# Weighing the experts' rows on ScalarE and VectorE, tile by tile, in place of four wide products on GpSimd

## The chip, the core and the metric

The kernel runs on one core of one Trainium2 chip. The core has five engines with a queue of instructions each: TensorE (matrix products, shown as PE), VectorE (DVE), ScalarE (ACT), GpSimd (POOL) and SyncE (SP), which here only issues DMAs. They run beside each other and wait for each other by semaphores. The metric is the device time of one execution in microseconds. The kernel before took 278.6 us, the median of 3 runs (278.25 to 279.1).

## The reference, cut to what matters

The input is `x`, 4 sequences of 512 tokens with 128 features. Each token is normalised, and two branches are computed of it and added to `x`:

```
xn = layernorm(x)
a  = attn_block(xn)       # windowed attention, 16 heads; a gated state-space scan; an MLP of 128-512-128 with gelu
f  = expert_block(xn)     # 8 experts, top 2
return x + a + f

# expert_block, per token
logits = router(xhat);  w, selected = top_k(logits, 2);  w = softmax(w)
eo[e]    = gelu(xn_e @ w1[e] + b1[e]) @ w2[e] + b2[e]     # 128-512-128
combined = w[0] * eo[selected[0]] + w[1] * eo[selected[1]]
f = (combined - mean) * rsqrt(var + eps) * out_ln_w + out_ln_b
```

The change is about the line `combined`, and about when the mean and variance of it are taken.

## The kernel before, in words

A tile is 128 tokens (one for each partition) by 128 features; there are T = 16 tiles, four for each of the NB = 4 sequences. Each engine's program walks over the four sequences (`attend(b, ...)`) and has twelve points in each (`beside(n)`). At these points a table, PLAN, says how many steps of the expert part are put in: 39 blocks of 128 rows, each gathered from DRAM, taken through one expert and scattered back to DRAM by GpSimd's indirect DMAs. The order on each engine is thus written out by hand. All 39 blocks are done by the time that the last sequence's attention starts.

Then SyncE loads the experts' rows back in token order into `rowsk[:, k, t, :]` (in the space of `pk`, the experts' weights, which the trace calls it by), with k the first or second choice and t the tile. `gw[:, k, t]` holds the softmax weight of the choice for each token. What follows, all in the last sequence (b = 3) and behind it:

- GpSimd multiplies the rows by their weights (`weigh(h, k)`, line 527, instruction of line 530), in four instructions of eight tiles: half h of the tiles, choice k. Three stand at point 4 (behind the last attention block), the fourth at point 6, behind the small power of line 456 that the second layernorm needs.
- VectorE has `combine(h)` (line 1197) at points 8 and 9: it adds the two weighted choices of a half in one instruction (line 1209), takes statistics of the eight tiles (line 1211) and a short chain of small instructions (lines 933 to 935, 1216 to 1219) that ends with the variance.
- GpSimd raises that to the power -0.5 (line 549) and multiplies it with the negated mean (line 551).
- ScalarE normalises the eight tiles of a half, one instruction each (line 688), VectorE multiplies by `out_ln_w` (`shape`, line 1224) and adds the attention branch (`out`, line 1230), SyncE stores.

The attention branch of sequence 3 runs through the same stretch: VectorE's gate product (line 1142), the sum x2 (1144), its statistics (1147 to 1154), GpSimd's power (456), four normalisations into `hh`, shown as oT (1161), TensorE's transposes (853), ScalarE's copy hT (641), and the MLP: first layer (873), gelu (653), second layer (880). The third sequence's MLP (`mlp(b - 1)`) stands between; its sum is line 1180. ScalarE's gelu needs another function table than the exponentials of the attention; `warm(ACT.Gelu, ...)` at line 633 has it loaded early, by one small instruction (line 596).

Of the kernel before, what the change touches and what calls it, by code (L numbers as in the profile page):

```python
# [7 lines left out]
ALU = mybir.AluOpType  # L8
ACT = mybir.ActivationFunctionType
# [7 lines left out]
P = 128  # L17
D = 128
NB, SEQ = 4, 512
T = NB * SEQ // P  # L20
# [6 lines left out]
E, FF, K = 8, 512, 2  # L27
# [85 lines left out]
def program(nc, x_d, const_d, vec_d, row_d, wqkv_d, wo_d, wug_d, bw_d, cw_d, m1_d, m2_d,  # L113
# [5 lines left out]
    with ctx:  # L119
# [6 lines left out]
        def sem(name):  # L126
            return ctx.enter_context(nc.semaphore(name))
# [150 lines left out]
        nmr3_ready = sem("nmr3_ready")  # L278
        act_norm3 = sem("act_norm3")
        shaped3 = sem("shaped3")  # L280
        pool_weigh = sem("pool_weigh")
        gates = sem("gates")
        logit_read = sem("logit_read")
        pe_logit = sem("pe_logit")
# [130 lines left out]
        def _(pool):  # L415
# [108 lines left out]
                        gather(t)  # L524
                    pool.wait_ge(oid_ready, 1)

            def weigh(h, k):
                own = slice(h * T // 2, (h + 1) * T // 2)
                row = rowsk[:, k, own, :]
                pool.tensor_tensor(row, row, gw[:, k, own].unsqueeze(2).to_broadcast([P, T // 2, D]), ALU.mult  # L530
                                   ).then_inc(pool_weigh, 1)

            def end(n):
                if n == 4:
                    for b in range(NB):
                        pool.wait_ge(gathered[b], 16 * K)
                    pool.wait_ge(gates, 3)
                    weigh(0, 0)
                    weigh(0, 1)
                    weigh(1, 0)  # L540
                if n == 6:
                    weigh(1, 1)

            sequences(attend, step, start=start, end=end)

            for h in range(2):
                own = slice(h * T // 2, (h + 1) * T // 2)
# [7 lines left out]
        def _(act):  # L555
# [45 lines left out]
            def attend(b, beside):  # L601
                act.wait_ge(pe_q, b + 1)
                act.activation(qT[:, :], GA[:, :], ACT.Identity, scale=float(DH) ** -0.5).then_inc(act_q, 1)
                act.wait_ge(pe_k, b + 1)
                act.wait_ge(dve_kx, b + 1)
                need(act, act_kx, b)
                act.activation(kT[:, :], GB[:, :], ACT.Identity).then_inc(act_k, 1)
                beside(0)
                act.wait_ge(pe_drive, b + 1)
                act.wait_ge(dve_scan, b + 1)  # L610
                act.activation(drive[:, :], GC[:, :], ACT.Identity, bias=vec[:, V_BU:V_BU + 1]).then_inc(act_drive, 1)
                act.wait_ge(act_k, b + 1)
                act.wait_ge(pe_scores, NCH * b + NCH)
                mine = spread(b)[1]
                for i, (m, g) in enumerate(mine):
                    ins = act.activation(kx[:, m, g, W:], kT[:, :], ACT.Identity,  # L616
                                         scale=const[:, C_HEAD + 4 * g + m:C_HEAD + 4 * g + m + 1])
                    if i == len(mine) - 3:
                        beside(1)
                ins.then_inc(act_kx, 1)  # L620
                beside(2)
                act.wait_ge(pe_gate, b + 2)
                act.activation(gate[:, :], GB[:, :], ACT.Tanh, scale=0.5).then_inc(act_gate, 1)
                beside(3)
                warm(ACT.Exp, 2 * b)
                for c in range(NCH):
                    act.wait_ge(dve_sub, NCH * b + c + 3)

                    act.wait_ge(dve_pT, NCH * b + c + 1)
                    act.activation(pr[:, c % 2, :], sc[:, c % 2, :], ACT.Exp).then_inc(act_exp, 1)  # L630
                act.wait_ge(pe_y, b + 1)
                act.activation(yS[:, :], GA[:, :], ACT.Identity).then_inc(act_y, 1)
                warm(ACT.Gelu, 2 * b + 1)
                for n in range(4, 6):
                    beside(n)
                if b:
                    mlp(b - 1, [GA, GB, GA, GB])
                for n in range(6, 9):
                    beside(n)
                act.wait_ge(pe_hT, b + 1)  # L640
                act.activation(hT[:, :], GC[:, :], ACT.Identity, scale=vec[:, V_G2:V_G2 + 1],
                               bias=vec[:, V_B2:V_B2 + 1]).then_inc(act_hT, 1)
                beside(9)
                if b == NB - 1:
                    mlp(b, [GA, GB, GC, GA])
                for n in range(10, STEPS):
                    beside(n)

            def mlp(b, banks):
                need(act, pe_mlp2, b)  # L650
# [273 lines left out]
        def _(v):  # L924
# [270 lines left out]
            HT2 = T // 2  # L1195

            def combine(h):
                n = [h * 8]
                tiles = range(h * HT2, (h + 1) * HT2)

                def link3(ins):
                    n[0] += 1
                    ins.then_inc(comb_chain, 1)
                    v.wait_ge(comb_chain, n[0])

                v.wait_ge(pool_weigh, 2 * h + 2)
                own = slice(h * HT2, (h + 1) * HT2)
                mine = ln3[:, h, :, :]
                link3(tt(comb[:, own, :], rowsk[:, 0, own, :], rowsk[:, 1, own, :], ALU.add))
                for t in tiles:  # L1210
                    ins = v.bn_stats(st3[:, t % HT2, :], comb[:, t, :])
                link3(ins)
                moments(st3[:, 0:HT2, :], mine, comb_chain)
# [17 lines left out]

            def end(n):

                if n == 8:
                    combine(0)
                if n == 9:
                    combine(1)

            sequences(attend, step, start=start, end=end)
            shape(0)  # L1240
# [43 lines left out]
```

## Time and profile before

| | us |
|---|---|
| median of 3 runs | 278.6 (278.25 to 279.1) |
| the profiled execution | 277.38 |
| its span, first to last instruction | 275.6 |
| busy in the span: TensorE | 201.6 |
| VectorE | 187.0 |
| GpSimd | 157.8 |
| ScalarE | 142.2 |

The page's times and the trace's are of the profiled execution, which was shorter than the median by 1.2 us; its span leaves out 1.8 us of start and end. Busy shares tell little here, since each stretch has another limit. The stretch of the change is the last 38 us, from the end of the last attention block (238 us) on.

### The profile page before, as it was taken

Reading aid. Unit: us, or ns where it says so; the run is one execution under the profiler, and the core shown is the slowest. Engines: PE = TensorE matmul, PEld = TensorE weight load, DVE = VectorE, ACT = ScalarE, POOL = GpSimd, SP = SyncE. Lnnn points to the kernel's source line nnn. Section 1 sums busy time; section 2 is a strip of 40 time slices with the busy share of each in tenths; the row PEclk is TensorE's granted clock in tenths of the full one; section 3 lists DMA queues with packets and bytes.
Section 4 is the critical chain, followed back from the end, with each engine's and each line's share of the span. In section 5 each row is a group of like instructions: output and inputs, shape, how many; then the busy total and the mean of one; then the engine's idle time right before and its main releaser. Section 6 shows DMA issues by size and latency. Waiting matters only on the chain.

```text
span 275.6 us, 5998 instructions
## 1 busy us (share of the span) xinstructions
PE 201.6 (73%) x2151; PEld 150.9 (55%) x2151; DVE 187.0 (68%) x500; ACT 142.2 (52%) x349; POOL 157.8 (57%) x147
## 2 busy tenths in 40 slices
PE   0045502785999998678999997879999958686840
PEld 0032301243999886337699684366997934346440
DVE  3995899997275159796622379976235299788954
ACT  1059550128576888234647794255477832421481
POOL 1530063886277778876656777875542437884330
PEclk9999975797599999997999999979999999889795
DMA  6637002930168987400656976005565007300005
GB/s 201 203 98 208 0 0 92 337 149 5 30 189 267 387 282 191 156 2 10 194 161 188 299 213 207 4 12 174 148 206 195 19 31 222 86 2 1 0 9 143
DMA packets 23023, 36.65 MB, mean 133 GB/s; under 512 B 2833, under 2 KB 16402, under 8 KB 22994
## 3 DMA queue, kind: packets, MB, share of 16 engines
q1 hardware_dynamic: 20498, 31.15, 36.3%
q0 software_dynamic: 2496, 5.12, 6.6%
q8 instruction: 17, 0.28, 0.4%
q14 instruction: 12, 0.10, 0.2%
HBM read 30.56 MB, written 5.70 MB: 132 GB/s over the span
## 4 chain that ended last, share of the span: by engine, by line
DVE 38%; PE 36%; POOL 11%; issue 7%; ACT 3%; DMA 2%; SPq 1%; POOLq 0%; ACTq 0%; DVEq 0%
PE S L897 10%; PE EO L908 10%; DVE smax L1111 4%; DVE sc L1116 4%; POOL expert_rows L504 4%; POOL xg L497 4%; DVE S L1109 3%; DVE pS L1122 3%; PE OV L880 3%; DVE pT L1036 2%; POOL pT L465 2%; DMA x<-in_x 2%; PE XT L889 1%; PE GA L873 1%; PE GB L873 1%
## 5 line engine op out<-in xcount | busy, mean ns | idle before, releaser
L504 POOL DMA_INDIRECT expert_rows<-eo,oid x39 | 43.7, 1121 | 34.5 <-DVE eo L1187 28.4
L497 POOL DMA_INDIRECT xg<-token_rows,gid x39 | 41.3, 1060 | 22.0 <-PE XT L889 10.0
L663 ACT ACTIVATE heT<-S,pk 128x128 f32<-128x128 f32 x156 | 44.6, 375 | 10.8 <-PE S L897 10.3
L465 POOL TENSOR_TENSOR pT<-pS,const 128x512 f32<-128x512 f32 x32 | 40.5, 1275 | 10.0 <-DVE pS L1122 9.9
L1187 DVE TENSOR_TENSOR eo<-EO,pk 128x128 f32<-128x128 f32 x39 | 11.3, 291 | 50.8 <-PE EO L908 45.9
L897 PE MATMUL S<-xeT,pk 128*128 128x128 f32 x312 | 44.7, 290 | 0.0
L807 PE MATMUL S<-kx,qT 128*32 128x256 f32 x512 | 34.8, 397 | 12.0 <-DVE sc L1116 6.8
L908 PE MATMUL EO<-pk,heT 128*128 128x128 f32 x312 | 43.0, 282 | 0.7 <-DVE eo L1187 0.7
L897 PEld LDWEIGHTS S<-xeT,pk 128*128 128x128 f32 x312 | 41.2, 206 | 1.6 <-issue 1.4
L630 ACT ACTIVATE pr<-sc 128x256 f32<-128x256 f32 x32 | 13.4, 418 | 54.1 <-DVE sc L1116 54.1
L908 PEld LDWEIGHTS EO<-pk,heT 128*128 128x128 f32 x312 | 39.6, 199 | 1.1 <-ACT heT L663 0.6
L807 PEld LDWEIGHTS S<-kx,qT 128*32 128x32 f32 x512 | 15.0, 113 | 23.6 <-DVE sc L1116 11.1
L673 ACT ACTIVATE xeT<-XT,pk 128x128 f32<-128x128 f32 x39 | 18.1, 464 | 17.8 <-PE XT L889 16.0
L771 PE MATMUL OV<-pT,vx 128*32 128x64 f32 (+1 forms) x512 | 15.1, 243 | 12.9 <-POOL pT L465 12.5
L771 PEld LDWEIGHTS OV<-pT,vx 128*32 128x32 f32 x512 | 9.9, 122 | 26.0 <-POOL pT L465 25.8
L1080 DVE TENSOR_SCALAR kx<-kT,const 128x512 f32<-128x512 f32 x39 | 16.3, 486 | 0.0
L616 ACT ACTIVATE kx<-kT,const 128x512 f32<-128x512 f32 x25 | 16.2, 716 | 0.0
L517 POOL TENSOR_TENSOR pT<-pT,valf 128x1248 f16<-128x1248 f16 x1 | 4.2, 4188 | 19.8 <-DVE pT L1032 19.8
L880 PEld LDWEIGHTS OV<-m,gT 128*128 128x128 f32 x128 | 14.9, 192 | 0.8 <-issue 0.7
L880 PE MATMUL OV<-m,gT 128*128 128x128 f32 x128 | 14.9, 275 | 0.0
L1111 DVE TENSOR_REDUCE smax<-S 128x8 f32<-128x256 f32 x32 | 13.6, 424 | 1.1
L1116 DVE TENSOR_TENSOR sc<-S,smax 128x256 f32<-128x256 f32 x32 | 13.6, 424 | 1.1
(185 smaller groups left out, 352.3 us busy)
## 6 DMA issues: line engine op xcount, KB each, us to landing
pk<-in_pk SPq DMA_DIRECT2D x39, 579.0 KB, 5.3
token_rows<-xhat SPq DMA_DIRECT2D x8, 256.0 KB, 3.6
pk<-expert_rows SPq DMA_DIRECT2D x8, 256.0 KB, 4.8
x<-in_x SPq DMA_DIRECT2D x4, 256.0 KB, 3.8
xg<-token_rows,gid POOLq DMA_INDIRECT x39, 4.9
expert_rows<-eo,oid POOLq DMA_INDIRECT x39, 4.6
m<-in_m SPq DMA_DIRECT2D x2, 256.0 KB, 3.5
out<-comb SPq DMA_DIRECT2D x1, 512.0 KB, 3.2
```

What stands on the lines that cost most here:

```text
L465: pool.tensor_tensor(pT[:, k, :, :, :].rearrange("p a g s q -> p (a g) s q"), pS[:, k, :, :].rearrange("p a g q -> p (a g) q").unsqueeze(2 ...
L497: pool.indirect_dma_start(xg[:, u, :], None, xh_d, bass.IndirectOffsetOnAxis(ap=gid[:, t:t + 1], axis=0)).then_inc(row_in[u], 16)
L504: pool.indirect_dma_start(es_d, bass.IndirectOffsetOnAxis(ap=oid[:, t:t + 1], axis=0), eo[:, u, :], None).then_inc(row_out[u], 16)
L663: ins = act.activation(heT[:, u, c * P:(c + 1) * P], S[u][:, c * P:(c + 1) * P], ACT.Gelu, bias=pk[:, b1 + c:b1 + c + 1])
L673: act.activation(xeT[:, u, :], XT[:, 0:P], ACT.Identity, scale=pk[:, w + K_EW:w + K_EW + 1], bias=pk[:, w + K_EB:w + K_EB + 1]).then_inc(a ...
L771: last = mm(OV[g * W:(g + 1) * W, kb * W:(kb + n) * W], vx[:, kb, g * W:(g + 1) * W], rhs, start=first, stop=(kb == NBLK - 1), skip_group_ ...
L807: last = mm(S[c % 2][m * W:(m + 1) * W, k * 256:(k + 1) * 256], qT[:, j * W:(j + 1) * W], kx[:, m, :, j * W:(j + 2) * W], start=True, stop ...
L880: last = mm(OV[:, t * P:(t + 1) * P], gT[:, c, t * P:(t + 1) * P], m2[:, c, :], start=False, stop=(c == FC - 1), skip_group_check=True)
L897: last = mm(S[u][:, c * P:(c + 1) * P], pk[:, w + c * P:w + (c + 1) * P], xeT[:, u, :], start=True, stop=True)
L908: last = mm(EO[:, 0:P], heT[:, u, c * P:(c + 1) * P], pk[:, w + c * P:w + (c + 1) * P], start=(c == 0), stop=(c == FC - 1))
L1111: v.tensor_reduce(smax[:, c % 2, :], own, AX_X, ALU.max).then_inc(dve_max, 1)
L1116: tt(sc[:, c % 2, :].rearrange("p (u k) -> p u k", u=8), own, smax[:, c % 2, :].unsqueeze(2).to_broadcast([P, 8, W]), ALU.subtract).then_i ...
```

## The change

ScalarE multiplies the rows of the first choice by their weights, one instruction for each of the 16 tiles, right behind the last attention block and ahead of the load of the gelu table. VectorE then computes `rowsk1 * gw1 + rowsk0` in one instruction for each tile. `combine` is cut in two: `combine(0)` at point 6, ahead of the four normalisations of the attention branch, `statistics(0)` at point 7, `combine(1)` at point 8, `statistics(1)` at point 9. GpSimd has no wide product left.

```diff
@@ gpsimd
-            def weigh(h, k):
-                own = slice(h * T // 2, (h + 1) * T // 2)
-                row = rowsk[:, k, own, :]
-                pool.tensor_tensor(row, row, gw[:, k, own].unsqueeze(2).to_broadcast([P, T // 2, D]), ALU.mult
-                                   ).then_inc(pool_weigh, 1)
-
-            def end(n):
-                if n == 4:
-                    for b in range(NB):
-                        pool.wait_ge(gathered[b], 16 * K)
-                    pool.wait_ge(gates, 3)
-                    weigh(0, 0)
-                    weigh(0, 1)
-                    weigh(1, 0)
-                if n == 6:
-                    weigh(1, 1)
-
-            sequences(attend, step, start=start, end=end)
+            sequences(attend, step, start=start)
@@ scalar
                 act.activation(yS[:, :], GA[:, :], ACT.Identity).then_inc(act_y, 1)
+                if b == NB - 1:
+                    for h in range(2):
+                        weigh(h)
                 warm(ACT.Gelu, 2 * b + 1)
...
+            def weigh(h):
+                act.wait_ge(gates, 3)
+                for b in range(h * NB // 2, (h + 1) * NB // 2):
+                    act.wait_ge(gathered[b], 16 * K)
+                for t in range(h * T // 2, (h + 1) * T // 2):
+                    ins = act.activation(rowsk[:, 0, t, :], rowsk[:, 0, t, :], ACT.Identity, scale=gw[:, 0, t:t + 1])
+                ins.then_inc(act_weigh, 1)
@@ vector
             def combine(h):
-                n = [h * 8]
-                tiles = range(h * HT2, (h + 1) * HT2)
+                v.wait_ge(act_weigh, h + 1)
+                for t in range(h * HT2, (h + 1) * HT2):
+                    ins = stt(comb[:, t, :], rowsk[:, 1, t, :], gw[:, 1, t:t + 1], rowsk[:, 0, t, :], ALU.mult, ALU.add)
+                ins.then_inc(comb_chain, 1)
+
+            def statistics(h):
+                n = [h * 8 + 1]
+                mine = ln3[:, h, :, :]
...
-                v.wait_ge(pool_weigh, 2 * h + 2)
-                own = slice(h * HT2, (h + 1) * HT2)
-                mine = ln3[:, h, :, :]
-                link3(tt(comb[:, own, :], rowsk[:, 0, own, :], rowsk[:, 1, own, :], ALU.add))
-                for t in tiles:
+                v.wait_ge(comb_chain, n[0])
+                for t in range(h * HT2, (h + 1) * HT2):
                     ins = v.bn_stats(st3[:, t % HT2, :], comb[:, t, :])
                 link3(ins)
...
             def end(n):
 
+                if n == 6:
+                    combine(0)
+                if n == 7:
+                    statistics(0)
                 if n == 8:
-                    combine(0)
+                    combine(1)
                 if n == 9:
-                    combine(1)
+                    statistics(1)
```

How the order on the engines moves: on VectorE, between the last variance of the attention branch (`ln`) and the statistics of the first half (`st<-comb`), the kernel before has the normalisations (`oT<-x,ln`), the third sequence's sum (`xhat`) and the wide add (`comb<-pk`, where `pk` is the space of the experts' rows):

```order
L1154 TENSOR_SCALAR ln<-ln 128x4 [waits dve_chain]
L1161 TENSOR_SCALAR oT<-x,ln 128x128 [waits rstd_ready]
L1161 TENSOR_SCALAR oT<-x,ln 128x128 x3
L1180 TENSOR_TENSOR xhat<-OV,mix 128x512 [waits xh_out2,pe_mlp2]
L1209 TENSOR_TENSOR comb<-pk 128x1024 [waits pool_weigh]
L1211 BN_STATS st<-comb 128x6 [waits comb_chain]
L1211 BN_STATS st<-comb 128x6 x7
```

And the changed kernel, in its own line numbers (1194 is the multiply-add, 1155 the normalisation, 1208 the statistics):

```order
L1148 TENSOR_SCALAR ln<-ln 128x4 [waits dve_chain]
L1194 SCALAR_TENSOR_TENSOR comb<-pk,gw 128x128 [waits act_weigh]
L1194 SCALAR_TENSOR_TENSOR comb<-pk,gw 128x128 x7
L1155 TENSOR_SCALAR oT<-x,ln 128x128 [waits rstd_ready]
L1155 TENSOR_SCALAR oT<-x,ln 128x128 x3
L1208 BN_STATS st<-comb 128x6 [waits comb_chain]
L1208 BN_STATS st<-comb 128x6 x7
```

Eight multiply-adds stand where VectorE had only the wait for `rstd_ready` (GpSimd's power), and the statistics of the first half come ahead of the third sequence's sum.

On ScalarE, from the last attention block to the first gelu of the third sequence's MLP, the kernel before has:

```order
L630 ACTIVATE pr<-sc 128x256 [waits dve_pT,dve_sub] x8
L632 ACTIVATE yS<-GA 128x512 [waits pe_y]
L596 ACT_TABLE_LOAD
L596 ACTIVATE spare<-const 128x1 [waits act_warm]
L653 ACTIVATE gT<-GA,vec 128x512 [waits pe_mlp1,pe_mlp2]
L653 ACTIVATE gT<-GB,vec 128x512 [waits pe_mlp1]
```

And the changed kernel at the same place:

```order
L613 ACTIVATE pr<-sc 128x256 [waits dve_pT,dve_sub] x8
L615 ACTIVATE yS<-GA 128x512 [waits pe_y]
L640 ACTIVATE pk<-pk,gw 128x128 [waits gathered1,gathered0,gates]
L640 ACTIVATE pk<-pk,gw 128x128 x7
L640 ACTIVATE pk<-pk,gw 128x128 [waits gathered3,gathered2,gates]
L640 ACTIVATE pk<-pk,gw 128x128 x7
L579 ACT_TABLE_LOAD
L579 ACTIVATE spare<-const 128x1 [waits act_warm]
L647 ACTIVATE gT<-GA,vec 128x512 [waits pe_mlp1,pe_mlp2]
L647 ACTIVATE gT<-GB,vec 128x512 [waits pe_mlp1]
```

Sixteen scalings are now ahead of the table load and of the gelus.

## Rows read from the trace of the kernel before

**Rows 1.** The page: the span, and the chain's shares by engine.
```profile
span 275.6 us, 5998 instructions
DVE 38%; PE 36%; POOL 11%; issue 7%; ACT 3%; DMA 2%; SPq 1%; POOLq 0%; ACTq 0%; DVEq 0%
```

**Rows 2.** Chain of waits, 200 to 276 us: start, us, what.
```profile
245.38 2.22 DVE mix L1142
...
251.56 1.81 issue
```

**Rows 3.** VectorE's timeline: start, us, engine, line, operation, tiles, [idle before it].
```profile
250.20 0.17 DVE L1154 TENSOR_SCALAR ln<-ln 128x4 f32<-128x4 f32 x1
251.52 2.70 DVE L1161 TENSOR_SCALAR oT<-x,ln 128x128 f32<-128x128 f32 x4 [1.15 <-POOL ln L456]
...
255.98 1.64 DVE L1211 BATCH_NORM_STATS2 st<-comb 128x6 f32<-128x128 f32 x8
...
263.36 0.17 DVE L1219 TENSOR_SCALAR ln<-ln 128x8 f32<-128x8 f32 x1
265.02 1.23 DVE L1224 TENSOR_TENSOR comb<-comb,ow 128x1024 f32<-128x1024 f32 x1 [1.49 <-ACT comb L688]
...
269.56 1.23 DVE L1224 TENSOR_TENSOR comb<-comb,ow 128x1024 f32<-128x1024 f32 x1 [2.06 <-ACT comb L688]
```

**Rows 4.** GpSimd's timeline behind the last attention block.
```profile
241.44 5.60 POOL L530 TENSOR_TENSOR pk<-pk,gw 128x1024 f32<-128x1024 f32 x3
250.45 1.04 POOL L456 TENSOR_TENSOR ln<-ln,power 128x4 f32<-128x4 f32 x1 [3.41 <-DVE ln L1154]
251.47 1.89 POOL L530 TENSOR_TENSOR pk<-pk,gw 128x1024 f32<-128x1024 f32 x1
258.89 2.01 POOL L549 TENSOR_TENSOR rstd<-ln,power 128x8 f32<-128x8 f32 x1 [5.53 <-DVE ln L1219]
260.98 0.20 POOL L551 TENSOR_TENSOR nmr<-ln,rstd 128x8 f32<-128x8 f32 x1
263.61 1.64 POOL L549 TENSOR_TENSOR rstd<-ln,power 128x8 f32<-128x8 f32 x1 [2.43 <-DVE ln L1219]
265.33 0.98 POOL L551 TENSOR_TENSOR nmr<-ln,rstd 128x8 f32<-128x8 f32 x1
```

**Rows 5.** ScalarE's timeline behind the last attention block.
```profile
238.28 1.28 ACT L596 ACT_TABLE_LOAD   x1
...
245.50 0.69 ACT L653 ACTIVATE gT<-GA,vec 128x512 f32<-128x512 f32 x1 [5.73 <-PE GA L873]
...
261.23 0.69 ACT L653 ACTIVATE gT<-GA,vec 128x512 f32<-128x512 f32 x1 [0.17 <-PE GA L873]
...
266.34 3.19 ACT L688 ACTIVATE comb<-comb,nmr,rstd 128x128 f32<-128x128 f32 x8 [1.35 <-POOL nmr L551]
```

**Rows 6.** TensorE's timeline behind the last attention block.
```profile
248.28 3.73 PE L880 MATMUL OV<-m,gT 128*128 128x128 f32 x32
254.27 0.65 PE L853 MATMUL GC<-const,oT 128*128 128x128 f32 x4 [2.25 <-DVE oT L1161]
255.79 1.72 PE L873 MATMUL GA<-hT,m 128*128 128x512 f32 x2 [0.87 <-ACT hT L641]
...
260.17 1.02 PE L873 MATMUL GA<-hT,m 128*128 128x512 f32 x2
```

**Rows 7.** By line, whole run: shortest/median/longest ns, first and last start, form.
```profile
L1142 DVE SCALAR_TENSOR_TENSOR mix<-gate,mix x4: 691/692/2209, 77.2 to 245.4; 128x512 f32<-128x512 f32 x4
L1161 DVE TENSOR_SCALAR oT<-x,ln x16: 333/338/1927, 84.7 to 253.9; 128x128 f32<-128x128 f32 x16
L1209 DVE TENSOR_TENSOR comb<-pk x2: 1214/1220/1225, 254.7 to 259.4; 128x1024 f32<-128x1024 f32 x2
```

**Rows 8.** Stretches: length; busy PE, PEld, DVE, ACT, POOL; granted clock; DMA share; GB/s.
```profile
236.50:237.00 0.50, 0.27 (x8) 0.00 (x0) 0.47 (x2) 0.00 (x0) 0.50 (x1) 1.00 0.02 6
...
256.50:257.00 0.50, 0.50 (x2) 0.29 (x1) 0.50 (x4) 0.00 (x0) 0.00 (x0) 0.50 0.00 0
```

More of the change, by code:

```diff
@@ L280, in program @@
         shaped3 = sem("shaped3")
-        pool_weigh = sem("pool_weigh")
+        act_weigh = sem("act_weigh")
         gates = sem("gates")
```

## The prediction

> **What bounds the kernel now.** I read the page first (engine shares, slices, chain shares), then the chain of waits over its last 35 us, then each engine's timeline there, and last the durations of single lines over the whole run, which tell a stretched instruction from a long one. The page gives VectorE 38% and TensorE 36% of the chain [rows 1]. The chain shows that from 240 us on, behind the last attention block, it is VectorE almost without a break. The reader is to see two places in it where VectorE does not work although it is named. The gate product of line 1142 took 2.21 us at 245.38, and right after it was issued at 251.52 the first of the four normalisations of line 1161 stood for 1.81 us [rows 2]. By line, these two have a median of 0.692 us (longest 2.209) and 0.338 us (longest 1.927) [rows 7]. GpSimd's timeline tells what was beside them: the three wide products from 241.44 to 247.04, and the fourth from 251.47 to 253.36 [rows 4]; the first stall ends 0.55 us after the former (a product of 0.55 to 0.69 us then runs), the second with the latter. So the wide products on GpSimd were not free while they were off the chain: they cost the chain 2.209 - 0.692 = 1.52 us and 1.927 - 0.333 = 1.59 us. That is the Trainium skill's rule too (GPSIMD Engine Reference, "1. Specifications": GpSimd shares its SBUF interfaces with VectorE and collides with VectorE instructions that have two SBUF inputs or run in a 2-port mode); the trace agrees, by the pair 2.209 against 0.692.
>
> Behind that the end is a relay: VectorE's statistics of the second half end at 263.53 [rows 3], GpSimd takes 1.64 us for the power and 0.98 us for the product with the mean [rows 4], ScalarE normalises eight tiles in 3.19 us from 266.34 [rows 5], VectorE shapes from 269.56 [rows 3]. From there to the end, 275.6 - 269.56 = 6.04 us, nothing is touched. The last MLP is beside it: TensorE's chunks start at 255.79, ScalarE's last gelu is at 261.23 and ends at 261.92, and only then can the first half be normalised [rows 5, 6].
>
> **The change, on VectorE.** Five terms up to the second half's variance.
> 1. Line 1142 without a GpSimd product beside it: -1.52 us.
> 2. Line 1161 likewise: -1.59 us.
> 3. The wait for GpSimd's small power ahead of line 1161. It runs from the end of line 1154 (250.20 + 0.17 = 250.37) to 251.52, 1.15 us [rows 3]. Now the first eight multiply-adds stand there, which wait for nothing that is late: their rows have been landed since about 236.5, where the DMA share falls to 0.02 [rows 8], and ScalarE is through with them by 241.5 (below). -1.15 us.
> 4. Two wide adds go, 1.22 us each [rows 7]: -2.44 us.
> 5. Sixteen multiply-adds of 128x128 come, with a per-partition column as scalar. No row of before has this form. Below, the 128-wide statistics: eight in 1.64 us, 0.205 each [rows 3]. Above, the same operation at 512 elements, 0.69 us [rows 7]. Nearest are the four of line 1161, of the same width and with columns as scalars: 2.70 us less the stall of 1.59 is 1.11 us for four [rows 3], the last of them 0.34, so a step of (1.11 - 0.34) / 3 = 0.257 us. I take this: eight are 7 x 0.257 + 0.34 = 2.14 us, two groups 4.28 us.
>
> Sum: -1.52 - 1.59 - 1.15 - 2.44 + 4.28 = -2.42 us. The second variance stands at 263.53 - 2.42 = 261.1. At the bounds of term 5 the sum is -3.4 (16 x 0.205) and +4.3 (16 x 0.69 = 11.0).
>
> The page of the skill on VectorE speaks against many small instructions ("VectorE: DVE Perf Modes", the section on the TRN2 errata: a fixed cost per instruction, so prefer tiles of 512 elements). Its fitted fp32 formula, (N+151)/0.96 ns, gives 0.291 us for 128 elements; as an estimate by that page, with no overlap, sixteen would be 4.65 us and the sum -2.05. No row shows this form, so nothing here decides between 0.257 and 0.291.
>
> **The change, on ScalarE.** The sixteen scalings stand between yS and the load of the gelu table, which started at 238.28 and took 1.28 us [rows 5]. The nearest rows are the eight normalisations of the end, same shape and engine, 3.19 us: a step of (3.19 - 0.48) / 7 = 0.387 us [rows 5]. Sixteen take 15 x 0.387 + 0.48 = 6.29 us, from 238.28 to 244.57; the table is in at 245.85, its warming instruction 0.2 us later. The first gelu of the third MLP, which TensorE let start at 245.50, starts at 246.1: +0.6 us. Bounds: no delay up to 0.35 a step; 16 x 0.48 = 7.7 us, one after the other, gives +2.0. What queues behind it: four gelus, then TensorE's second layer, which ran 3.73 us from 248.28 [rows 6] and now ends at 252.0 + 0.6 = 252.6. The transposes of the normalised rows follow it on TensorE. Before they started at 254.27 [rows 6], when VectorE's line 1161 was done. Now that is done at: 250.37 - 1.52 = 248.85, plus 2.14 for the multiply-adds, plus 1.11 = 252.1. So the transposes go at 252.6, 1.67 us earlier, with TensorE and no longer VectorE as what is last there. The 0.6 us hide in VectorE's gain, and would cost nothing up to +2.2.
>
> **The change, on GpSimd.** Four products of 1.87 to 1.89 us go. Nothing else waited behind the first three; the power of line 456 waits for VectorE anyway. Now that power and the one of the first half run beside VectorE's multiply-adds. What such a meeting costs either way: a power stretched from 1.64 to 2.01 us, a small product from 0.20 to 0.98 (265.33 to 266.31, released when VectorE's wide product of 265.02 ended at 266.25) [rows 3, 4]. The power may end up to 1 us later, and the multiply-adds cover just that: 249.97 against their end at 251.0.
>
> **The relay at the end.** The last MLP starts 1.67 us earlier, at 254.1. Its first chunk took 1.72 us, since the granted clock was at half, the lower of its two levels (0.50), in 256.5 to 257 [rows 6, 8]; TensorE had stood idle from 252.0 to 254.3 just before. That idle stretch goes, so the clock is likelier to stay at 2.4 GHz, where a chunk takes 1.02 us at most [rows 6]: 4 x 1.02 + 0.69 after 254.1 is 258.9 for the end of the last gelu; at half clock it is 261.92 - 1.67 = 260.3. The first half's normalisation then runs to 262.1 or 263.4. The second half: variance 261.1, power 1.64, 262.8; the product needs 0.20, or up to 1.0 as VectorE shapes the first half beside it: 263.1 to 263.9. ScalarE begins the second half at 263.1 to 264.1 in either case of the clock, against 266.34. I take 263.7: -2.6 us. The clock hardly matters, since what it gives, the relay of the second half takes.
>
> The profiled execution took 277.38 us for a span of 275.6, and is 1.2 us under the median of 278.6. Forecast: span 273.0, execution 274.8, median 278.6 - 2.6 = 276.0.
>
> **Rivals.**
> A. ScalarE carries the end. For it: it gets 6.3 us more in front of a table load and four gelus. If the scalings are not overlapped (+2.0), the second layer ends at 254.0, the transposes win only 0.25 us, and at half clock the last gelu ends at 261.7, the first half's normalisation at 264.8, the second's begins there: -1.5 us, 277.1. Against it: 0.387 a step is measured on the same form.
> B. More than forecast. Multiply-adds at 0.21 and GpSimd's last product not held up: variance 260.3, ScalarE's second half from 262.3 if the first is done (full clock): -4.0, 274.6.
> C. The gain is handed to waiting. GpSimd cannot get in between the multiply-adds and then between the two wide operations of VectorE that shape and add the first half (1.23 us each [rows 3]), so that the last power or its product ends only behind them, 2.5 us after 262.1 or 263.4, at 264.7 to 265.9: -1.6 to -0.4, in the middle 277.6. For it: 0.98 against 0.20. Against: the power of 258.89 ran beside the wide add and lost only 0.37. A milder form of it is no change: the meeting also holds up VectorE, by what line 1142 shows, for one power (1.04) and part of another.
> D. Slower: the multiply-add is dear. Its place is lines 1194 of the changed kernel, both groups. ScalarE's second half starts at 263.7 + 16 (p - 0.257), so the gain is gone at p = 0.257 + 2.6 / 16 = 0.42 us each. The only multiply-adds of this size of tile in the trace are 0.69 (512 wide), and 2.21 with GpSimd beside it; at 0.55, from stalls at GpSimd's powers and no overlap, the end moves by -2.6 + 4.7 = +2.1: 280.7. Against: 128-wide VectorE instructions take 0.28 to 0.34 whatever they do, and a wide two-input add (1.22) ran beside a power unstretched.
> E. The change doesn't do what it says: VectorE's stalls at 1142 and 1161 had another cause and stay, then only -1.15 - 2.44 + 4.28 = +0.7 us is left, and the time is 278.6 to 279.3. Against: both end with a GpSimd product, and three other executions of line 1142 had none beside them and took 0.69.
>
> **Numbers.** Forecast (-1.8 to -3.4) 0.60; A 0.10, B 0.12, C 0.10, D 0.04, E 0.04. What this measurement can tell from no change is 0.3%, 0.84 us. Faster by more: forecast, A, B and six tenths of C, 0.88. Within it: the rest of C and most of E, 0.08. Slower: D, and E at its upper end, 0.04. The range must leave out no more than 2 in 10: from B's 274.6 to C's middle, 277.6. The forecast's own range is 275.2 to 276.8.
>
> **What would show it.** Line 1142's successor at 0.69 us in all four blocks and the four normalisations at 1.11 us in all: terms 1 and 2. No wait for GpSimd's power ahead of them: term 3. Eight multiply-adds in about 2.1 us: term 5; if 3.4 or more, the forecast is wrong. The gelu table loaded near 244.6 and the second layer ending near 252.6; if the transposes wait for VectorE instead, term 5 or the power was too dear. The last MLP's granted clock at 1.00; and ScalarE's second half starting near 263.7, released by GpSimd. If it is released by its own first half, the clock stayed low and ScalarE was the end.

## The result and the profile after

| | before | changed |
|---|---|---|
| median of 11 runs | 278.6 us (277.4 to 279.5) | 276.14 us (275.3 to 277.7) |
| ratio | | 0.9921, 95% interval 0.9895 to 0.9948 |
| the profiled execution, its span | 277.38, 275.6 | 276.14, 274.3 |

The change gained 2.5 us in the median (1.4 to 2.9 by the interval of the ratio); 2.6 were forecast.

The spans differ by only 1.3 us, and a reader must not take that for the effect: everything in front of the change's stretch is the same code, and yet the stretch began 1.43 us later in the second profile. In the twelve profiles after the first, the gate product of the last sequence begins anywhere from 245.0 to 247.6 us. What moves that beginning was not looked into. So I read all profiles from that instruction on: **tail** is the time from the start of the last gate product to the end of VectorE's last add. It is 27.46 us before (245.38 to 272.84) and 24.79 after (246.81 to 271.60): -2.67 us. The changed kernel run again had 24.78; of every other kernel the tail was read in one profile.

VectorE's timeline of the changed kernel (start, us, engine, line, operation, tiles, idle before it and what ended it). Line 1136 is the gate product (1142 before), 1194 the multiply-adds, 1155 the normalisations (1161), 1208 the statistics (1211), 1221 the shaping (1224), 1227 the add of the attention branch (1230):

```profile
246.81 0.69 DVE L1136 SCALAR_TENSOR_TENSOR mix<-gate,mix 128x512 f32<-128x512 f32 x1
...
250.12 0.17 DVE L1148 TENSOR_SCALAR ln<-ln 128x4 f32<-128x4 f32 x1
250.19 2.18 DVE L1194 SCALAR_TENSOR_TENSOR comb<-pk,gw 128x128 f32<-128x128 f32 x8
252.30 1.11 DVE L1155 TENSOR_SCALAR oT<-x,ln 128x128 f32<-128x128 f32 x4
253.32 1.64 DVE L1208 BATCH_NORM_STATS2 st<-comb 128x6 f32<-128x128 f32 x8
...
256.66 2.18 DVE L1194 SCALAR_TENSOR_TENSOR comb<-pk,gw 128x128 f32<-128x128 f32 x8
...
262.13 0.17 DVE L1216 TENSOR_SCALAR ln<-ln 128x8 f32<-128x8 f32 x1
262.52 1.23 DVE L1221 TENSOR_TENSOR comb<-comb,ow 128x1024 f32<-128x1024 f32 x1 [0.21 <-ACT comb L682]
263.78 1.23 DVE L1227 TENSOR_TENSOR comb<-comb,xhat 128x1024 f32<-128x1024 f32 x1
268.32 1.23 DVE L1221 TENSOR_TENSOR comb<-comb,ow 128x1024 f32<-128x1024 f32 x1 [3.31 <-ACT comb L682]
```

The gate product takes 0.69 us instead of 2.21 [rows 2], the four normalisations 1.11 instead of 2.70 [rows 3], and no bracket stands behind them any more: VectorE comes out of its eight multiply-adds at 252.3 and finds the power of line 456 ready. GpSimd and ScalarE at the same time:

```profile
250.37 1.07 POOL L456 TENSOR_TENSOR ln<-ln,power 128x4 f32<-128x4 f32 x1 [7.48 <-DVE ln L1148]
256.23 1.64 POOL L532 TENSOR_TENSOR rstd<-ln,power 128x8 f32<-128x8 f32 x1 [4.78 <-DVE ln L1216]
...
262.39 1.64 POOL L532 TENSOR_TENSOR rstd<-ln,power 128x8 f32<-128x8 f32 x1 [4.24 <-DVE ln L1216]
264.10 0.97 POOL L534 TENSOR_TENSOR nmr<-ln,rstd 128x8 f32<-128x8 f32 x1
...
239.56 4.77 ACT L640 ACTIVATE pk<-pk,gw 128x128 f32<-128x128 f32 x16
244.35 1.28 ACT L579 ACT_TABLE_LOAD   x1
...
246.93 0.69 ACT L647 ACTIVATE gT<-GA,vec 128x512 f32<-128x512 f32 x1 [1.08 <-PE GA L867]
...
265.10 3.18 ACT L682 ACTIVATE comb<-comb,nmr,rstd 128x128 f32<-128x128 f32 x8 [2.61 <-POOL nmr L534]
```

The power of line 456 ran from 250.37 to 251.44 right beside the multiply-adds, 1.07 us against 1.04 [rows 4]. The last small product (line 534) took 0.97 us, as before [rows 4], and ended 0.06 us behind VectorE's wide add of 263.78 to 265.01. The chain names it: it passes from VectorE's variance to GpSimd, to ScalarE and back (columns: start, us, what):

```profile
262.39 1.64 POOL rstd L532
264.02 0.04 issue
264.06 1.02 POOLq L119
265.08 0.02 issue
265.10 0.49 ACT comb L682
```

TensorE's timeline in the changed kernel, up to the last MLP:

```profile
249.71 3.73 PE L874 MATMUL OV<-m,gT 128*128 128x128 f32 x32
253.47 0.66 PE L847 MATMUL GC<-const,oT 128*128 128x128 f32 x4
254.99 1.12 PE L867 MATMUL GA<-hT,m 128*128 128x512 f32 x2 [0.87 <-ACT hT L627]
```

And one stretch of that MLP (stretch, length, busy PE, PEld, DVE, ACT, POOL, granted clock, DMA share, GB/s):

```profile
256.50:257.00 0.50, 0.50 (x3) 0.26 (x2) 0.50 (x3) 0.40 (x1) 0.50 (x1) 1.00 0.00 0
```

The transposes (847) follow the second layer (874) without a gap, where there were 2.25 us of idle [rows 6], and the clock is 1.00 against 0.50 [rows 8].

### The profile page after: what moved, and what is told of

It is laid out like the page before. It is cut to its first block, busy times and chain, and to the rows that moved or that the text cites. A ratio compares the mean times of both kernels' runs of the same rounds, so it can differ in the third digit from the quotient of the medians.

```text
span 274.3 us, 6024 instructions
## 1 busy us (share of the span) xinstructions
PE 202.6 (74%) x2151; PEld 151.3 (55%) x2151; DVE 185.4 (68%) x514; ACT 147.2 (54%) x365; POOL 150.0 (55%) x143
## 4 chain that ended last, share of the span: by engine, by line
PE 38%; DVE 37%; POOL 10%; issue 7%; ACT 3%; DMA 2%; POOLq 0%; SPq 0%; ACTq 0%; DVEq 0%
PE S L891 10%; PE EO L902 10%; POOL expert_rows L504 4%; DVE smax L1105 4%; DVE sc L1110 4%; POOL xg L497 4%; DVE S L1103 3%; DVE pS L1116 3%; PE OV L874 3%; DVE pT L1030 2%; POOL pT L465 2%; PE S L801 2%; DMA x<-in_x 2%; DVE comb L1194 2%; PE XT L883 1%
## 5 line engine op out<-in xcount | busy, mean ns | idle before, releaser
L801 PE MATMUL S<-kx,qT 128*32 128x256 f32 x512 | 36.0, 410 | 11.9 <-DVE sc L1110 6.7
L801 PEld LDWEIGHTS S<-kx,qT 128*32 128x32 f32 x512 | 15.6, 117 | 24.0 <-DVE sc L1110 10.7
```

The source lines that it names most:

```text
L801: last = mm(S[c % 2][m * W:(m + 1) * W, k * 256:(k + 1) * 256], qT[:, j * W:(j + 1) * W], kx[:, m, :, j * W:(j + 2) * W], start=True, stop ...
```

## The experiments

The theory: **GpSimd and VectorE hold each other off.** While a wide GpSimd product runs, a VectorE instruction that has two operands in SBUF (or the first of the four normalisations, which has one and two columns) stands until the product's end. The other way round, a GpSimd instruction whose turn comes while a VectorE instruction with two operands in SBUF is under way stands until that one's end. So most of the gain is not work saved on the chain, but silence on GpSimd. The first rival: the gain comes from the order on VectorE, and the products' engine doesn't matter. The medians below are of 6 to 12 runs (a single run for the last), with the kernel before on the same chip; since single runs scatter by over 1 us from in front of the stretch, the tail decides where they are close.

| kernel | median, before beside it | ratio, 95% interval | tail | against the changed |
|---|---|---|---|---|
| changed, again | 276.7, 278.7 | 0.9916 (0.9879 to 0.9952) | 24.78 | -0.01 |
| 1 order alone | 278.1, 278.8 | 0.9976 (0.9944 to 1.0008) | 26.68 | +1.89 |
| 2 unread products on GpSimd | 279.2, 278.8 | 1.0021 (0.9991 to 1.0052) | 28.28 | +3.49 |
| 3 multiply-adds behind | 277.8, 278.8 | 0.9964 (0.9927 to 1.0000) | 26.30 | +1.51 |
| 4 wide add later | 275.5, 278.8 | 0.9880 (0.9836 to 0.9925) | 24.02 | -0.77 |
| 5 bias column | 277.1, 278.5 | 0.9938 (0.9909 to 0.9967) | 24.84 | +0.05 |
| 6 both choices on ScalarE | 277.5, 278.5 | 0.9959 (0.9939 to 0.9979) | 26.84 | +2.05 |
| 7 sum early too | 275.6, 278.7 | 0.9888 (0.9840 to 0.9937) | 23.29 | -1.50 |
| 8 tiles shared too | 273.0, 278.7 | 0.9822 (0.9772 to 0.9872) | 22.20 | -2.59 |
| 9 add tile by tile | 275.2, 278.7 | 0.9886 (0.9840 to 0.9931) | 24.05 | -0.74 |
| 11 as 3, shaping later | 275.8, 277.7 | one run | 25.39 | +0.60 |

**1. The order alone, products kept on GpSimd.** The diff shows the calls only; `combine` is cut in two as in the changed kernel and keeps its wide add.

```diff
--- before
             def end(n):
+                if n == 6:
+                    combine(0)      # the wide add of the first half
+                if n == 7:
+                    statistics(0)
                 if n == 8:
-                    combine(0)
+                    combine(1)
                 if n == 9:
-                    combine(1)
+                    statistics(1)
```

> The kernel before with only the new order on VectorE: the wide add of the first half ahead of the four normalisations, its statistics behind them, then the third sequence's sum, the add of the second half and its statistics. The four wide products stay on GpSimd. Theory (a GpSimd product holds VectorE off while it runs): the gate product keeps its 2.2 us, the first normalisation still stands until the fourth product ends, so only the first wide add leaves the chain, into the wait for the power: -1.2 us against before. Rival (the stalls had another cause, or went with the order): -2.4 us or more, with the normalisations at 1.1 us in all.

Measured: -0.78 us in the tail against before, -0.7 in the median (which alone is not clear of no change: the interval reaches 1.0008). VectorE and GpSimd in it:

```profile
246.82 2.23 DVE L1142 SCALAR_TENSOR_TENSOR mix<-gate,mix 128x512 f32<-128x512 f32 x1
...
251.75 1.22 DVE L1200 TENSOR_TENSOR comb<-pk 128x1024 f32<-128x1024 f32 x1
253.90 2.69 DVE L1161 TENSOR_SCALAR oT<-x,ln 128x128 f32<-128x128 f32 x4 [0.94 <-POOL ln L456]
...
251.92 1.95 POOL L456 TENSOR_TENSOR ln<-ln,power 128x4 f32<-128x4 f32 x1 [3.41 <-DVE ln L1154]
253.86 1.88 POOL L530 TENSOR_TENSOR pk<-pk,gw 128x1024 f32<-128x1024 f32 x1
...
263.95 6.25 ACT L688 ACTIVATE comb<-comb,nmr,rstd 128x128 f32<-128x128 f32 x16
```

Both stalls are there within 0.02 us, as the theory wants; the rival is out. The gain is less than the 1.2 I expected. One thing I had not thought of: the power, which began 0.17 us behind a wide add, took 1.95 instead of 1.04 us, so that behind the add VectorE still waits 0.94. Against that the last small product, with no wide instruction beside it this time, took 0.20 us and ended 1.2 us earlier, counted from the gate product (19.71 us behind it, 20.93 before). But ScalarE came to it only at 267.03: it normalises all sixteen tiles in a row, so the last MLP sets the end here, which the stalled normalisations keep late. TensorE stood idle for 3.19 us ahead of its transposes, its granted clock was then 0.50 from 258 to 261 us, and the first two chunks of the MLP's first layer took 2.07 and 1.56 us, against 1.12 and 1.02 in the changed kernel. Had ScalarE waited for the small product only, it would have begun almost 0.5 us earlier, at 19.74 instead of 20.21 us behind the gate product (an estimate: the product's end and the 0.03 us from it to ScalarE). That is about what is missing to 1.2.

**2. The changed kernel with four products on GpSimd that nobody reads.**

```diff
+            def unread(n):
+                own = slice((n // 2) * T // 2, (n // 2 + 1) * T // 2)
+                pool.tensor_tensor(scratch[:, n, :, :], rowsk[:, 1, own, :],
+                                   gw[:, n % 2, own].unsqueeze(2).to_broadcast([P, T // 2, D]), ALU.mult
+                                   ).then_inc(pool_unread, 1)
...                                   # scratch lies in the space of kx, which the attention is done with
...                                   # three at point 4, the fourth at point 6, as before
```

> The changed kernel with four products of eight tiles put back on GpSimd where they stood, each of the second choice's rows by the weights, written to a tile that nobody reads. They multiply for nothing and nothing waits for them; only their place on GpSimd and their traffic are as before. Theory: the gate product goes from 0.69 to about 2.2 us; the fourth product starts behind the small power and stretches whatever VectorE runs then, the multiply-adds or the normalisations, by up to 1.9 us; together +2.5 to +3.4 us against the changed kernel. Rival (the gain came from the data's path, the order or the split of the products over two engines, and not from GpSimd's silence): within 0.5 us of the changed kernel.

Measured: +3.49 us in the tail, 279.2 us in the median: the whole gain is gone, and in the tail 0.8 more, though nothing waits for these products. One of the eight multiply-adds of line 1213 took 1.98 us, where the median is 0.35. The timeline:

```profile
247.63 2.21 DVE L1155 SCALAR_TENSOR_TENSOR mix<-gate,mix 128x512 f32<-128x512 f32 x1
...
252.53 3.83 DVE L1213 SCALAR_TENSOR_TENSOR comb<-pk,gw 128x128 f32<-128x128 f32 x8
256.28 1.10 DVE L1174 TENSOR_SCALAR oT<-x,ln 128x128 f32<-128x128 f32 x4
...
253.77 1.91 POOL L531 TENSOR_TENSOR kx<-pk,gw 128x1024 f32<-128x1024 f32 x1
```

And a stretch of the last MLP in it, with the columns as above:

```profile
260.00:261.00 1.00, 1.00 (x3) 0.48 (x2) 1.00 (x4) 0.00 (x0) 0.80 (x1) 0.50 0.00 0
```

The gate product loses 1.52 us, the multiply-adds, which now meet the fourth product, 3.83 - 2.18 = 1.65: 3.2 us on VectorE. The last MLP, behind 3.17 us of idle on TensorE (2.25 before), ran at half clock (0.50), and ScalarE, waiting for it, adds the last 0.3. This settles that a busy GpSimd is the cause: the same instructions everywhere else, and products that write to a tile which VectorE does not touch. Which part of the chip the two engines share, no run shows.

**3. The first eight multiply-adds behind the normalisations.**

```diff
-                if n == 6:
-                    combine(0)
                 if n == 7:
+                    combine(0)
                     statistics(0)
```

> The changed kernel with the first eight multiply-adds behind the four normalisations and not ahead of them, so that VectorE waits for GpSimd's power again. Theory (term 3): an idle of 1.1 us comes back ahead of the normalisations, and the end is +1.1 us later than in the changed kernel, although the transposes don't come earlier, since TensorE is busy with the second layer until 253.4. Rival (the last MLP decides): the transposes go up to 2 us earlier, or nothing moves: within 0.3 us.

Measured: the idle of 1.15 us is back, and the tail is +1.51 us, where I had +1.1. The transposes win 0.19 us, no more (6.47 against 6.66 us behind the gate product), since TensorE is busy. Of the 1.51 us, 1.37 are there at VectorE's second variance (16.86 against 15.49 us behind the gate product): the wait of 1.15, and 0.22 of overlap between neighbouring instructions that the new places lose. The last 0.14 is on GpSimd, whose power now meets the shaping (+0.90) while its product is free (0.20 against 0.97):

```profile
250.59 1.12 DVE L1155 TENSOR_SCALAR oT<-x,ln 128x128 f32<-128x128 f32 x4 [1.15 <-POOL ln L456]
...
262.73 1.22 DVE L1221 TENSOR_TENSOR comb<-comb,ow 128x1024 f32<-128x1024 f32 x1
...
262.90 2.54 POOL L532 TENSOR_TENSOR rstd<-ln,power 128x8 f32<-128x8 f32 x1 [4.24 <-DVE ln L1216]
265.52 0.20 POOL L534 TENSOR_TENSOR nmr<-ln,rstd 128x8 f32<-128x8 f32 x1
```

The power begins 0.17 us behind the start of a wide multiplication and takes 2.54 us. In the changed kernel it begins 0.13 us ahead of one (262.39, 262.52) and takes 1.64. Whether the shaping is the cause was tried by keeping it back until both are done:

```diff
+            v.wait_ge(nmr3_ready, 2)
             shape(0)
             out(0, 2)
```

> The kernel with the first multiply-adds behind the normalisations, and in addition VectorE shapes the first half only when GpSimd's power and product of the second half are done. Without the addition the power took 2.54 us instead of 1.64: it began 0.17 us behind the start of a wide multiplication on VectorE, whereas in the changed kernel it began 0.13 us ahead of it and took 1.64. Theory (whichever reaches the shared access first keeps it to its end): the power takes 1.64 again, ScalarE's second half starts 0.9 us earlier in the stretch (18.9 us behind the start of the gate product instead of 19.8). Rival (the power was long for another reason): 2.5 us again, no change or later.

Measured: power 1.64 us, product 0.20, ScalarE's second half 18.90 us behind the gate product. The tail, +0.60 against the changed kernel, is below experiment 3 by 0.91. So the shaping it was that stretched the power. The margin itself was not varied; it rests on comparing profiles: powers 0.17 us behind the start of a two-operand SBUF instruction were stretched in all of them, powers 0.13 to 0.20 us ahead of one in none.

**4. The wide add of the first half behind GpSimd's last product.**

```diff
             shape(0)
+            v.wait_ge(nmr3_ready, 2)
             out(0, 2)
             shape(1)
```

> The changed kernel, but VectorE adds the attention branch to the first half only when GpSimd's last small product (power by mean, second half) is done. In the changed kernel that product took 0.97 us instead of 0.20 and ended when VectorE's wide add did. Theory (VectorE's wide add holds GpSimd off): the product takes 0.2 us, ScalarE's second half starts 0.8 us earlier, and the wide add finds room in VectorE's idle 3.3 us: -0.8 us. Rival (the product is slow by itself when it follows a power, or the add is late now and delays the end): 0 or later.

Measured: the product takes 0.20 us (264.00 to 264.20), the add begins at 264.29, and the tail is 0.77 us shorter. An instruction of VectorE that starts 0.6 us later brings the end forward.

**9. The same add in eight pieces, no wait.**

```diff
-                tt(comb[:, own, :], comb[:, own, :], acc[:, own, :], ALU.add).then_inc(out_ready, 1)
+                    for t in range(last * TB):     # for the first half only
+                        ins = tt(comb[:, t, :], comb[:, t, :], acc[:, t, :], ALU.add)
+                    ins.then_inc(out_ready, 1)
```

> The changed kernel with the wide add of the attention branch to the first half (1.23 us, eight tiles) cut into eight adds of a tile each; nothing else. Theory (a VectorE instruction with two SBUF inputs holds GpSimd off until it ends, so that what counts is its length): GpSimd's small product gets in between two of them and takes 0.2 to 0.5 us instead of 0.97, -0.5 to -0.8 us, although VectorE works 0.6 us longer, inside its idle 3.3 us. Rival (back to back, the small ones hold it off as well): the product takes 1 to 2 us, and the time is the same or longer.

```profile
263.10 1.71 DVE L1229 TENSOR_TENSOR comb<-comb,xhat 128x128 f32<-128x128 f32 x8
...
263.42 0.24 POOL L534 TENSOR_TENSOR nmr<-ln,rstd 128x8 f32<-128x8 f32 x1
```

The product starts in the middle of the eight and takes 0.24 us: -0.74 us in the tail. So GpSimd waits for the end of VectorE's single instruction, not for the end of the row of them.

**5. A bias column in ScalarE's scalings.**

```diff
-                    ins = act.activation(rowsk[:, 0, t, :], rowsk[:, 0, t, :], ACT.Identity, scale=gw[:, 0, t:t + 1])
+                    ins = act.activation(rowsk[:, 0, t, :], rowsk[:, 0, t, :], ACT.Identity, scale=gw[:, 0, t:t + 1],
+                                         bias=neg0[:, t:t + 1])      # zeros
```

> The changed kernel with a column of zeros as bias in ScalarE's sixteen scalings; the result is the same, only the instruction reads a second per-partition column. They took 4.77 us for sixteen, a step of 0.29 us, where I had counted 0.387 from the normalisations, which have a bias column. Theory (the bias column costs the difference): sixteen take about 6.3 us, the gelu table is in 1.5 us later, the first gelu of the third MLP 0.6 us later than TensorE would let it, and the end +0 to +0.6 us. Rival (the step depends on what else runs, not on the column): 4.8 us again, and no change.

Sixteen took 6.25 us instead of 4.77; one is 0.483 us long with the column and 0.387 without (shortest to longest):

```profile
L642 ACT ACTIVATE pk<-pk,neg,gw x16: 482/483/485, 240.0 to 245.8; 128x128 f32<-128x128 f32 x16
```

The theory holds. The first gelu came 0.32 us later than in the changed kernel, counted from the gate product (0.6 expected), and the end 0.05 us: 1.5 us more on ScalarE are covered at this place.

**6. Both choices on ScalarE, wide adds on VectorE.**

```diff
+                    for k in range(K):
+                        ins = act.activation(rowsk[:, k, t, :], rowsk[:, k, t, :], ACT.Identity,
+                                             scale=gw[:, k, t:t + 1])
...
-                    ins = stt(comb[:, t, :], rowsk[:, 1, t, :], gw[:, 1, t:t + 1], rowsk[:, 0, t, :], ALU.mult, ALU.add)
+                tt(comb[:, own, :], rowsk[:, 0, own, :], rowsk[:, 1, own, :], ALU.add).then_inc(comb_chain, 1)
```

> The changed kernel with both choices scaled by ScalarE, 32 instructions of 0.29 us, and VectorE's sixteen multiply-adds replaced by two wide adds of 1.22 us. Theory: ScalarE's table load is 4.6 us later, the first gelu 3.5 us later than in the changed kernel, the last MLP likewise, so that ScalarE begins the first half's normalisation at 262.8 and the second's at 266: +1 us against the changed kernel, although VectorE saves 1.7 us. Rival (VectorE alone sets the end, ScalarE has room): -1.5 us.

Measured: +2.05 us in the tail, where I had +1. The thirty-two took 9.44 us; the third sequence's second layer went 5.0 us later on TensorE. 3.5 of them are the wait for gelu, which has to empty the first layer's PSUM banks before TensorE can write to them again (3.49 us of idle). The other 1.5 are the clock, which I had not counted: behind that idle it was granted at 0.50, and the last two chunks of the first layer took 2.07 and 1.62 us, where the changed kernel has 1.12 and 1.02. A stretch there, columns as above:

```profile
252.00:253.00 1.00, 1.00 (x2) 0.48 (x3) 0.08 (x1) 0.28 (x1) 0.89 (x1) 0.50 0.00 0
```

VectorE's saving shows nowhere, since it waits 2.31 us for TensorE's second layer, and its wide add stretched the power beside it:

```profile
250.77 1.22 DVE L1196 TENSOR_TENSOR comb<-pk 128x1024 f32<-128x1024 f32 x1
...
250.94 1.95 POOL L456 TENSOR_TENSOR ln<-ln,power 128x4 f32<-128x4 f32 x1 [7.43 <-DVE ln L1150]
```

**7 and 8. A faster version.** On top of 4, the last sequence's sum moves to where VectorE waits for GpSimd, and then VectorE normalises three of the last eight tiles.

```diff
             shape(0)
+            sum_up(NB - 1)
             v.wait_ge(nmr3_ready, 2)
+            for t in range(T - 3, T):                    # 8 only; ScalarE leaves them out
+                ins = ts(comb[:, t, :], comb[:, t, :], rstd3[:, t:t + 1], nmr3[:, t:t + 1], ALU.mult, ALU.add)
+            ins.then_inc(own_norm3, 1)
             out(0, 2)
+            v.wait_ge(own_norm3, 1)
             shape(1)
             out(2, 3)
-            sum_up(NB - 1)
             out(3, 4)
```

> The kernel with the late add, and the last sequence's sum (from PSUM, 0.68 us) moved from between the last two adds to right behind the first half's shaping, where VectorE waits for GpSimd anyway and TensorE's second layer has been done for over a microsecond. It reads one operand from SBUF and one from PSUM. Theory (a one-SBUF-operand instruction does not hold GpSimd off): the small product stays at 0.2 us, and 0.6 us leave the end: -1.4 us against the changed kernel. Rival (any VectorE instruction in the way delays the product): the product takes 0.5 to 0.8 us and -0.8 is left.

> As before this one, and VectorE normalises three of the second half's eight tiles itself, in its idle time (0.26 us each), so that ScalarE has five. Theory: ScalarE's second half takes 2.0 instead of 3.2 us, the shaping follows about 1.1 us earlier: -2.5 us against the changed kernel, about 273.6 to 274 in the median. Rival (VectorE's own share, 0.8 + 1.2 us behind the small product, now comes last): -1.6 to -2.0.

Measured: tails of -1.50 and -2.59 us against the changed kernel, where I had -1.4 and -2.5. The second is 273.0 us in the median of six runs, 0.9822 of before. It is the fastest of all; against the changed kernel (276.7 on the same chip) the median gives 3.7 us, of which the tail accounts for 2.59. Its VectorE and GpSimd at the end:

```profile
261.98 0.69 DVE L1176 TENSOR_TENSOR xhat<-OV,mix 128x512 f32<-128x512 f32 x1
262.59 0.85 DVE L1247 TENSOR_SCALAR comb<-comb,rstd,nmr 128x128 f32<-128x128 f32 x3
263.36 1.22 DVE L1229 TENSOR_TENSOR comb<-comb,xhat 128x1024 f32<-128x1024 f32 x1
264.67 1.23 DVE L1223 TENSOR_TENSOR comb<-comb,ow 128x1024 f32<-128x1024 f32 x1
...
262.30 0.20 POOL L536 TENSOR_TENSOR nmr<-ln,rstd 128x8 f32<-128x8 f32 x1
```

The sum (line 1176), one of whose operands is in PSUM, runs across the small product without holding it, and the shaping starts with no wait for ScalarE left in front of it.

**10. The changed kernel again.** No edit.

> The changed kernel again, unaltered, on the chip of the other three, to compare them with: 276.1 within the spread of 275.3 to 277.7 seen so far. From the start of the gate product to the start of the last add it should take 24.1 us, as in its first profile, wherever the stretch begins in the span.

Its tail agrees to 0.01 us, its median is 276.7.

## Why the prediction was right

Step by step, by its own terms, counted from the start of the gate product.

- Terms 1 and 2, the two stalls of 1.52 and 1.59 us: both gone as worked out (0.69 and 1.11 us). Experiment 1 keeps both with the products, whatever the order; experiment 2 brings the first back, and a stall of 1.65 on the multiply-adds, which stand where the normalisations stood. Rival E is out.
- Term 3, the wait of 1.15 us: gone; it comes back with experiment 3. I held it possible that the power would be late by 1 us and be just covered. It was not late. That was luck, in the form of the instruction: beside eight small multiply-adds it takes 1.07, beside one wide add 1.95 (experiments 1, 6).
- Terms 4 and 5: eight multiply-adds to the next instruction took 2.11 and 2.10 us, 2.14 were counted. The measured instruction is 0.344 us long and they overlap to a step of 0.26. The estimate by the Trainium skill ("VectorE: DVE Perf Modes", the section on the TRN2 errata), 0.291 without overlap, from its formula for an fp32 `tensor_tensor` add, is a tenth too dear for such a row of them, and too cheap for the length of one; the measurement decides. Rival D needed 0.42.
- The sum: the second variance stood 18.15 us behind the gate product and now 15.49, -2.66; -2.42 was forecast. Measured, terms 4 and 5 make 4.21 - 2.50 = +1.71 instead of +1.84; the last 0.11 us is overlap between neighbours, as experiment 3 loses 0.22 of it.
- ScalarE: this step was mis-sized. I took 6.29 us for the sixteen from an instruction with a bias column; they took 4.77 (experiment 5 shows the column to be the difference). So the gelu was not 0.6 us late but had 1.08 us to spare, and the transposes went 2.23 instead of 1.67 us earlier. It changed nothing at the end, for the reason that the prediction gave: the last MLP and the first half's normalisation had slack.
- The clock stayed at its upper level, and the last gelu ended at 259.42, which is 12.61 us behind the gate product against 16.54 before, 3.9 us earlier: 2.23 by the transposes and 1.7 by the clock (the four chunks took 3.70 us instead of 5.40). "The clock hardly matters" was only true of this case. In experiments 1, 2 and 6, with an MLP late, ScalarE's normalisations ran in one row of sixteen, and in all three the half clock was part of it. At half clock with the early chain it was not tried.
- The relay: ScalarE's second half starts 18.29 us behind the gate product, 2.67 earlier (2.6 forecast). That it agrees so well is in part luck. The choice of 263.7 counts 2.6 us from the variance to ScalarE's second half, as if the product got away with being held for part of its time; it was held as before (0.97 us), and the way took 2.80. This error of +0.2 met the one of -0.24 in VectorE's sum. Rival C's mechanism is real, then, with 0.77 us at stake, and it was half in the forecast. That the power escaped it goes with a margin of 0.13 us (experiments 3 and 11).
- What spoke against rivals C and D was misread: that the power of 258.89 ran beside the wide add of 259.44 and lost only 0.37 [rows 4]. It began 0.17 us behind another instruction, a 128x512 add with both operands in SBUF (line 1169), and the changed kernel's power of 256.23, with a 128x512 add in front that has one operand in PSUM (line 1174), took 1.64. The first line is of the kernel before, the second of the changed:

```profile
258.72 0.68 DVE L1169 TENSOR_TENSOR mix<-x 128x512 f32<-128x512 f32 x1
256.06 0.69 DVE L1174 TENSOR_TENSOR xhat<-OV,mix 128x512 f32<-128x512 f32 x1
```

  So the loss is small because that add is short. Behind a 1.22 us add the same 0.17 us cost 0.90 (experiments 1, 3 and 6): 0.53 us more, by 0.54 us more of length. The wide add that began under the power cost it nothing, by this count.
- Rival A is bounded by experiments 5 and 6: 1.5 us more on ScalarE cost 0.05, 4.7 more cost 2.05, the half clock included.

## What to carry to other kernels

An instruction on GpSimd that is off the chain can still sit in it: look in VectorE's timeline for one execution of a line that is longer than its others, and see whether it ends with one on GpSimd, or its own usual length behind one. And a GpSimd instruction on the chain wants no wide two-operand instruction of VectorE under way when it begins: cut that in tiles, or put it behind, and the end comes earlier although VectorE does more or starts later (experiments 4 and 9). When the beginning of a stretch scatters more than the effect, measure from an instruction at its start.

## What the runs showed of the hardware

- VectorE and GpSimd hold each other off, and the hold lasts to the end of the instruction that is under way. A 128x512 two-operand instruction in SBUF took 2.21 instead of 0.69 us, with GpSimd's 1.87 us products beside it; the one just in front of it, with an operand in PSUM (line 1139, 244.65 to 245.34 in the kernel before), kept its 0.69 us. A power on GpSimd took 1.95 instead of 1.04 to 1.07, and 2.54 instead of 1.64, when it began 0.17 us behind a wide VectorE instruction, and its normal time when it began 0.13 us ahead of one.
- A power under way does not hold VectorE, unlike a wide product: in the changed kernel the 128x1024 multiplication of 262.52, with two operands in SBUF, took its usual 1.23 us beside the power of 262.39 to 264.03.
- Eight 128x128 VectorE instructions back to back let a GpSimd instruction in between at almost no cost (1.07 against 1.04, and 0.24 against 0.20), and lose nothing themselves: eight multiply-adds took 2.18 us beside a power and 2.19 without one (experiment 3).
- A per-partition bias column costs ScalarE 0.10 us in each 128x128 instruction: 0.483 against 0.387, and 6.25 against 4.77 us for sixteen.
